# Order of the first units, 512 wide embedding and a decoder with masked condition columns in an eight-core kernel

**Profiler page.** One profiled execution on the slowest core, in us unless ns is written; L12 is line 12 of the kernel. 1 busy time (PEld: TensorE's weight loads), 2 busy tenths in 40 slices (PEclk: granted clock), 3 DMA queues, 4 the chain that ended last, 5 costly groups with the idle time before them and its releaser, 6 DMA issues.

```text
span 155.4 us, 1926 instructions; the slowest of 8 cores (148.7 to 155.4 us)
## 1 busy us (share of the span) xinstructions
PE 134.7 (87%) x650; PEld 83.1 (53%) x650; DVE 83.6 (54%) x151; ACT 55.7 (36%) x87; POOL 61.8 (40%) x74
## 2 busy tenths in 40 slices
PE   6805999998999999999698969599999959999960
PEld 3202476455356654828534647387537247677750
DVE  5016976299250100052999595894257463456883
ACT  3014400663254321064531592485319311424100
POOL 4000940042141221039374782584401699602551
PEclk9995579999999999999999999857999986999998
DMA  4999999999999999845999999999810000000033
GB/s 124 149 190 382 358 332 330 328 342 332 343 328 329 342 324 320 249 122 151 299 281 276 317 344 345 337 333 331 189 57 0 0 0 0 2 4 0 28 123 119
DMA packets 8257, 34.05 MB, mean 219 GB/s; under 512 B 1604, under 2 KB 2124, under 8 KB 7480
## 3 DMA queue, kind: packets, MB, share of 16 engines
q1 hardware_dynamic: 7132, 31.53, 65.0%
q0 software_dynamic: 576, 2.10, 4.3%
q10 hardware_dynamic: 540, 0.31, 0.7%
HBM read 32.80 MB, written 1.05 MB: 218 GB/s over the span
## 4 chain that ended last, share of the span: by engine, by line
PE 60%; DMA 17%; DVE 10%; SPq 4%; issue 3%; ACT 2%; POOL 1%; DVEq 1%; POOLq 0%
PE bank L604 19%; DMA x<-in_x 12%; PE bank L677 8%; DMA tab<-in_tab 5%; PE bank L646 5%; PE bank L647 4%; PE bank L648 4%; PE bank L627 4%; SPq L274 4%; PE bank L635 2%; PE bank L834 2%; PE bank L832 2%; PE bank L869 2%; PE bank L793 2%; DVE h L1244 2%
## 5 line engine op out<-in xcount | busy, mean ns | idle before, releaser
L998 POOL TENSOR_TENSOR ops<-tt,ops 128x512 fp32r<-128x512 f32 x8 | 13.4, 1680 | 43.0 <-ACT ops L421 43.0
L604 PE MATMUL bank<-W,xop 128*128 128x512 f32 x48 | 14.8, 462 | 1.6 <-DVE W L1277 1.6
L677 PE MATMUL bank<-ring,csta 128*32 128x480 f32 x128 | 14.9, 573 | 0.0
L646 PE MATMUL bank<-W,ops 128*128 128x512 f32 x32 | 13.9, 436 | 0.0
L604 PEld LDWEIGHTS bank<-W,xop 128*128 128x128 f32 x48 | 10.4, 225 | 5.2 <-DVE W L1277 2.4
L627 PE MATMUL bank<-hidT 128*128 128x384 f32 x16 | 11.3, 877 | 1.5 <-POOL hidT L950 1.5
L647 PE MATMUL bank<-W,ops 128*128 128x512 f32 x32 | 12.6, 394 | 0.0
L648 PE MATMUL bank<-W,ops 128*128 128x512 f32 x32 | 12.5, 390 | 0.0
L604 PE MATMUL bank<-W,zop 128*128 128x512 f32 (+1 forms) x60 | 12.5, 357 | 0.0
L1182 DVE TENSOR_TENSOR Ust<-Uf,cstb 128x120 f32<-128x120 f32 x4 | 1.7, 422 | 18.1 <-DMA cstb<-in_cstb 14.3
L967 POOL TENSOR_SCALAR ve<-mv 128x1 f32<-128x1 f32 x12 | 3.4, 287 | 20.1 <-DVE mv L1218 18.3
(11 more groups left out here) (162 smaller groups left out, 253.3 us busy)
## 6 DMA issues: line engine op xcount, KB each, us to landing
ring<-in_W_dec SPq DMA_DIRECT2D x15, 960.0 KB, 10.9
mnr<-in_mnr SPq DMA_DIRECT2D x4, 768.0 KB, 6.9
xT<-in_xT SPq DMA_DIRECT2D x2, 512.0 KB, 7.3
raw<-in_W1T SPq DMA_DIRECT2D x2, 512.0 KB, 9.8
raw<-in_W1S SPq DMA_DIRECT2D x1, 1024.0 KB, 11.4
x<-in_x SPq DMA_DIRECT2D x4, 256.0 KB, 12.6
ring<-in_W1H SPq DMA_DIRECT2D x1, 1024.0 KB, 20.6
ring<-in_mlp_W SPq DMA_DIRECT2D x1, 1024.0 KB, 23.0
```

Source lines behind the costliest of these rows:

```text
L604: last = nc.tensor.matmul(dst[:, :], op(a, c), w[:, b, c, :], start=start and n == 0, stop=stop and n == len(order) - 1)
L646: nc.tensor.matmul(TS[t][:, :], part_of[HI], W1[:, blk, HI, c, :], start=(u == 0), stop=False)
L677: last = nc.tensor.matmul(UB[m % 2][c * Q:(c + 1) * Q, 0:BANK], cond[:, k, :], piece(j)[:, c, :], start=(k == 0), stop=(k == 1))
L998: nc.gpsimd.tensor_tensor(ops[:, u % 4, LO, :], tt[:, u % 2, :], ops[:, u % 4, HI, :].bitcast(F32), ALU.subtract).then_inc(op_lo, 1)
```

**Timings so far.**

| what | value |
|---|---|
| median of 3 runs | 157.23 us (155.57 to 157.91) |
| profiled execution's own time | 157.23 us |
| its span on the slowest core, core 5 | 155.4 us |
| spans of the 8 cores | 148.7 to 155.4 us |
| mean granted TensorE clock of the cores | 0.930 to 0.973 |
| TensorE busy, products | 134.7 us (87%), 650 instructions |
| VectorE busy | 83.6 us (54%), 151 instructions |
| ScalarE busy | 55.7 us (36%), 87 instructions |
| GpSimd busy | 61.8 us (40%), 74 instructions |
| read from HBM | 32.80 MB |
| chain that ended last | PE 60%, DMA 17%, DVE 10% |

**Computes.**

```python
U = (mu @ W_dec + b_dec).reshape(B, IN_DIM + 1, K)      # K = 30, IN_DIM = 512, mu has 256 values
param = jnp.einsum('bik,kj->bij', U, V)
x = x + jnp.einsum('bsd,bde->bse', x, param[:, :-1, :]) + param[:, -1, :][:, None, :]
# second layer, all of it on the new x
h = _ln(_ln(x, pw_g[pathway_ids], pw_b[pathway_ids]), cp_g[compartment_ids], cp_b[compartment_ids])
t = _ln(x, tm_g[time_steps], tm_b[time_steps])
m, n, r = (x + _mlp_ln(state, ...)[:, None, :] for state in (memory_state, noise_state, resource_state))
s = _ln(x, ms_g[scale_type], ms_b[scale_type])
w = jax.nn.softmax(aw)
cat = jnp.concatenate([w[0] * h, w[1] * t, w[2] * m, w[3] * n, w[4] * r, w[5] * s], axis=-1)
x = x + _mlp_ln(cat, int_W1, int_b1, int_W2, int_b2, int_g, int_be)
```

**Change tried.** The decoder's weights are no longer 32 columns with the condition in the first: for each group of four features of a quadrant the condition stands in four of the 32 columns (`cond_own`), and the other columns are zero. 16 products of 120 columns take the place of four products of 480 columns for a piece, and all groups of a chunk add up in 120 columns of a bank, so that each partition holds U of its own feature and of three neighbours. VectorE keeps the own one by a mask and a sum (`pick`), and the copies into Ur and the transfer to Uf are gone. The embedding has 512 columns instead of two halves of 256, and three of its four chunks come before the last piece pair. The unit products of the T block stand ahead of the decoder. The gain tables have 16 rows instead of 64 and are loaded first, small constants come through ScalarE's queue, three clearing operations of VectorE are gone, and the number of warm-up products goes from 8 to 14. x0 is loaded in two halves, the first one right behind the last piece; the MLP's loads and its products are moved back. Cut to its core:

```diff
+TWICE = 2 * CLASSES
 
 MPIECES = 8
 PIECES = 2 * MPIECES
 BANK = P * RANK // MPIECES
+OWN = 4
+GROUPS = Q // OWN
+WIDE = OWN * RANK
...
-JOBS = ["G0", "G1", "G2", "G3", "maskA", "maskB", "G4", "CP0", "ulast", "VcT", "G5", "CP1", "G6", "CP2", "CP3", "VA",
-        "G7", "VB", "XV0", "XV1", "XV2", "XV3", "mlp1", "hT0", "hidT", "hT1", "part_mlp", "vec", "hT2",
+JOBS = ["G0", "G1", "G2", "G3", "G4", "maskA", "maskB", "G5", "G6", "CP0", "ulast", "VcT", "G7", "CP1", "CP2", "CP3",
+        "VA", "VB", "XU", "XV0", "XV1", "XV2", "XV3", "hT0", "mlp1", "hT1", "hidT", "part_mlp", "vec", "hT2",
...
+            load(sp, idx_in, (idx_oh[0:TWICE, :], d["idx_oh"][0:TWICE]))
+            load(sp, tab_in, (tab[:, 0:D], d["tab"][:, 0:D]))
+            for more in load_half(0):
+                load(*more)
+            load(sp, late_tab_in, (tab[:, D:3 * D], d["tab"][:, D:3 * D]))
             load(sp, csta_in, (csta[:, :], d["csta"]))
-            load(*first_t)
-
-            sp.wait_ge(idx_zeroed, 1)
-            load(sp, idx_in, *[(idx_oh[q * Q:q * Q + CLASSES, :], d["idx_oh"][q * Q:q * Q + CLASSES]) for q in range(2)])
-            sp.wait_ge(tab_zeroed, 1)
-            load(sp, tab_in, (tab[0:CLASSES, :], d["tab"]), (tab[Q:Q + CLASSES, :], d["tab"]))
             for more in load_half(1):
                 load(*more)
-            sp.wait_ge(sel_zeroed, 1)
-            load(sp, sel_in, (sel[0:CLASSES, :, :], d["sel"]))
-            sp.wait_ge(cpb_zeroed, 1)
-            load(sp, cpb_in, *[(cpb_raw[q * Q:q * Q + CLASSES, :], d["cp_b"]) for q in range(2)])
+            load(sp, late_tab_in, (sel[0:TWICE, :, :], d["sel"]), (cpb_raw[:, :], d["cp_b"]))
             load_piece(0)
-            load(sp, V_in, (Vraw[0:Q, :], d["V"][0:Q]),
-                 (idx_oh[3 * Q:3 * Q + 2 * CLASSES, :], d["idx_oh"][3 * Q:3 * Q + 2 * CLASSES]))
+            load(sp, V_in, (Vraw[:, :], d["V"]), (idx_oh[3 * Q:P, :], d["idx_oh"][3 * Q:P]), (idxp[:, :], d["idxp"]))
             sp.wait_ge(zeroed, 6)
             load(sp, b1_in, (rest[CLASSES:CLASSES + 1, :], d["int_b1"]))
             load_piece(1)
             load(sp, s_in, (raw_ts[S_][:, :, :], d["W1S"]))
...
+            sp.wait_ge(tabr_ready, 4)
+            sp.wait_ge(stk_oh, 1)
+            sp.wait_ge(ohr_ready, 1)
+            load(sp, x0_in[0], (x0[:, 0:2, :], d["x0"][:, 0:2, :]))
             sp.wait_ge(lop_lo, 1)
+            load(sp, mnr_in[MNR_ORDER[0]], (mnr[:, MNR_ORDER[0], :, :], d["mnr"][MNR_ORDER[0]]))
             sp.wait_ge(op_used, UNITS)
-            load(sp, mnr_in[MNR_ORDER[0]], (mnr[:, MNR_ORDER[0], :, :], d["mnr"][MNR_ORDER[0]]))
-            to_features(sp, KC - 1)
             load(sp, mnr_in[MNR_ORDER[1]], (mnr[:, MNR_ORDER[1], :, :], d["mnr"][MNR_ORDER[1]]))
             sp.wait_ge(vb_first, 1)
             load(sp, mnr_in[MNR_ORDER[2]], (mnr[:, MNR_ORDER[2], :, :], d["mnr"][MNR_ORDER[2]]))
-            sp.wait_ge(tabr_ready, 4)
-            sp.wait_ge(stk_oh, 1)
-            sp.wait_ge(ohr_ready, 1)
-            for t in range(2):
-                load(sp, x0_in[t], (x0[:, t, :], d["x0"][t]))
-            load(sp, mlp_in, (hid[:, :], d["mlp_b1"]), (vec, d["mlp_b2"]))
             wait_job(sp, "VB")
             load(sp, mnr_in[MNR_ORDER[3]], (mnr[:, MNR_ORDER[3], :, :], d["mnr"][MNR_ORDER[3]]))
+            load(sp, x0_in[1], (x0[:, 2:4, :], d["x0"][:, 2:4, :]))
...
+            load(act, csts_in, (csts[:, :], d["csts"]))
...
-            def evacuate(m):
-                act.wait_ge(dec_used, 2 * (m + 1))
-                nc.scalar.activation(Ur[:, m * BANK:(m + 1) * BANK], UB[m % 2][:, 0:BANK], ACT.Copy).then_inc(u_row, 1)
...
             def decode(j):
 
                 m, k = divmod(j, 2)
-                if k == 0 and m >= 2:
-                    pe.wait_ge(u_row, m - 1)
+                c, half = divmod(m, MPIECES // KC)
+                if m == 0:
+                    pe.wait_ge(cond_ready, 2)
+                if k == 0 and half == 0 and c >= 2:
+                    pe.wait_ge(u_picked, c - 1)
                 for n, chunks in enumerate(piece_parts(j)):
                     if n == 0:
                         pe.wait_ge(ring_in[j % SLOTS], 16 * (j // SLOTS + 1))
                     else:
                         pe.wait_ge(dec_end_in, 16)
-                    for c in range(KC)[chunks]:
-                        last = nc.tensor.matmul(UB[m % 2][c * Q:(c + 1) * Q, 0:BANK], cond[:, k, :], piece(j)[:, c, :],
-                                                start=(k == 0), stop=(k == 1))
+                    for g in range(GROUPS // 2):
+                        for q in range(QUADS)[chunks]:
+                            last = nc.tensor.matmul(UB[c % 2][q * Q:(q + 1) * Q, 0:WIDE],
+                                                    cond_own[:, k, half * GROUPS // 2 + g, :],
+                                                    piece(j)[:, q, g * WIDE:(g + 1) * WIDE],
+                                                    start=(half == 0 and k == 0 and g == 0),
+                                                    stop=(half == 1 and k == 1 and g == GROUPS // 2 - 1))
                 last.then_inc(dec_used, 1)
...
+            def embed(chunks):
+
+                pe.wait_ge(xop_lo, 2)
+                for c in chunks:
+                    pe.wait_ge(ust_ready, c + 1)
+                    for n, (u_part, x_part) in enumerate(PASSES):
+                        last = nc.tensor.matmul(XU[:, :], Uop[:, u_part, c, :], xop[:, x_part, c, :],
+                                                start=(c == 0 and n == 0), stop=(c == KC - 1 and n == 2))
+                if c == KC - 1:
+                    last.then_inc(job_ready, 1)
...
-            pe.wait_ge(zeroed, 3)
-            warm_up(4)
-            pe.wait_ge(csta_in, 16)
+            pe.wait_ge(zeroed, 1)
+            warm_up(5)
             pe.wait_ge(ohr_ready, 1)
             pe.wait_ge(tabr_ready, 2)
             gain(0)
             gain(1)
             warm_up(1)
             gain(2)
-            warm_up(3)
+            warm_up(8)
             unit_product(0)
+            gain(3)
+            unit_product(1)
+            gain(4)
+            unit_product(2)
+            masks()
+            pe.wait_ge(csta_in, 16)
 
             for m in range(MPIECES):
+                if m + 5 < UNITS:
+                    gain(m + 5)
                 if m + 3 < UNITS:
-                    gain(m + 3)
-                if m + 1 < UNITS:
-                    unit_product(m + 1)
-                if m == 0:
-                    masks()
+                    unit_product(m + 3)
+                if m == MPIECES - 1:
+                    XU = claim("XU")
+                    embed(range(KC - 1))
                 decode(2 * m)
...
-            for chunks in (range(KC - 1), range(KC - 1, KC)):
-                for half in range(2):
-                    embed(half, chunks)
             expand(0)
             class_terms(0)
+            class_terms(1)
             expand(1)
-            class_terms(1)
+            class_terms(2)
             expand(2)
-            class_terms(2)
+            class_terms(3)
             expand(3)
-            class_terms(3)
             for chunks in (MNR_ORDER[:2], MNR_ORDER[2:]):
                 for t in range(2):
                     x_product(t, chunks)
-            mlp_first()
             x_product(2)
             h_transposed(0)
-            hidden_transposed()
             x_product(3)
             first_h_product()
+            mlp_first()
             h_transposed(1)
+            h_product(1, [0])
+            hidden_transposed()
+            h_product(1, [1, 2])
             mlp_second()
-            h_product(1, [0])
+            h_product(1, [3])
             vec_sum()
...
+            def both_parts(part, dst, src):
+
+                nc.vector.tensor_copy(dst, src).then_inc(tabr_ready, 1)
                 v.wait_ge(tabr_ready, 2 * part + 1)
-                nc.vector.tensor_tensor(tabr[Q:2 * Q, c0:c1], tab[Q:2 * Q, c0:c1], tabr[Q:2 * Q, c0:c1].bitcast(F32),
-                                        ALU.subtract).then_inc(tabr_ready, 1)
-
-            tables(0, 0, D)
+                nc.vector.scalar_tensor_tensor(out=dst, in0=dst.bitcast(F32), scalar=tab_low[0:TWICE, :], in1=src,
+                                               op0=ALU.mult, op1=ALU.add).then_inc(tabr_ready, 1)
...
+            def own_columns():
+
+                v.wait_ge(csta_in, 16)
+                v.wait_ge(zeroed, 7 + GROUPS)
+                for k in range(2):
+                    nc.vector.tensor_scalar(cond_own[:, k, :, :], group_of[:, :, :], cond[:, k, 0:1], None,
+                                            ALU.mult).then_inc(cond_ready, 1)
+
+            def pick(c):
+
+                v.wait_ge(dec_used, PIECES // KC * (c + 1))
+                nc.vector.tensor_tensor(picked[:, :].rearrange("p (s r) -> p s r", r=RANK),
+                                        UB[c % 2][:, 0:WIDE].rearrange("p (s r) -> p s r", r=RANK),
```

(91 more changed lines are left out.)

321 lines of the change are left out of this document (143 added, 178 removed).

**Predicted.** TensorE-bound, busy 134.7 us of 155.4 us; 4 us at the last piece, 1 us behind it and 3 us between 70 and 110 us, less 1.5 us: 157.2 - 6.5 = 150.7 us, 8 in 10 between 146.5 and 156.0 us.

**Effect.** Change in run time: +6.8%.

| | before | changed |
|---|---|---|
| median | 157.57 us (155.57 to 158.72, 4 runs) | 167.51 us (166.22 to 169.38, 4 runs) |
| ratio | 1 | 1.068, 95% interval 1.051 to 1.086 |
| span of the profiled execution, slowest core | 155.4 us | 165.5 us |
| spans of the 8 cores | 148.7 to 155.4 us | 161.1 to 165.5 us |
| mean of the 8 cores' spans | 151.9 us | 163.6 us |

A forecast was written before the change was run, and what follows sets the result against it.

The forecast's parts named there:

- The start: Kernel start: first unit's product near 13 us instead of 20.2 us; of 7 us some 4 reach the decoder's last piece.
- The narrow products: Decoder: 512 narrow products take 18 us against 13.7 us; extra 4.5 us mostly in transfer waits, 1.5 us not hidden.
- Behind the decoder: After the decoder: no transfer of U, three embedding products instead of twenty-four, picking (about 2 us) hidden: 1 us less.
- 3 us between 70 and 110 us: x products: early x removes most of TensorE's 2.8 us idle and part of the halved clock's cost, 3 us.
- The way to the other side: Decoder: weight loads not overlapping 120-column products make it 29.5 us, 16 us more; kernel near 161 us; slower had chance 0.08.

**Why the prediction was wrong.**

The prediction was 150.7 us, with a chance of 0.74 for over 2% faster and 0.08 for slower; measured were 167.5 us against 157.6 us. It had added up 4 us from an earlier start, 1 us behind the decoder and 3 us in the x products, less 1.5 us for the decoder's narrow products.

The main cause is the new order of work, in two places that the prediction's sum had no term for. First, the weights of the x products, which ScalarE, VectorE and GpSimd sum and split, were put behind work on x and h. With that order alone put back, the stretch from the first expansion to the first transposition of h went from 29.5 to 23.8 us (23.0 us before the change). Second, the small MLP, on TensorE and with it on VectorE and ScalarE, was put behind the first H product. With it alone put back, the stretch from the first to the last transposition of h went from 29.7 to 23.8 us (24.6 us before). These two stretches make 11.5 of the 11.8 us by which the mean span of the cores grew. With both orders put back, and the gathers of the pathway rows moved back too, the kernel took 157.17 us against 156.81 us before, ratio 1.006 with an interval of 0.998 to 1.014. The decoder with masked columns, the wide embedding and the earlier start are all still in that kernel, so together they are not the loss; but together they brought no gain either.

Point by point:

- The start. "Near 13 us instead of 20.2 us" for the first unit's product: in the mean of the cores it went from 19.85 to 15.11 us, so the step held for two thirds of its size. What failed is the next one, that 4 us of it reach the last piece: the decoder's last product starts at 70.8 us, 2.1 us later than before. The prediction took TensorE to be waiting for transfers in this stretch, with room for more work. It was not: before the change it stood idle 0.6 of the 48.9 us between the first unit's product and the decoder's last. In the changed kernel that stretch takes 6.8 us more: 2.3 us for nine of the twelve embedding products, which moved in from behind, 1.1 us for the narrow products, about 1 us more for the unit products, whose first 18 us ran at a granted clock of 0.94 instead of 0.99, and 2.2 us more of idle time (1.5 us of waits for pieces of W_dec, 1.3 us of a gain product that waits for ScalarE's copies of the masks, against 0.6 us before). The transfers did not come much earlier either: the queue issued the decoder's last load at 55.7 us instead of 56.3 us in the mean of the cores, since it waits for free slots of the ring.
- The narrow products. The prediction took 18 us for the decoder's products of 120 columns against 13.7 us for those of 480, by the time of 24 products of 128 columns, and that was mis-sized. Two pieces back to back ran in 1.85 us (64 records), so 16 pieces in 14.8 us: 1.1 us more than before, not 4.5 us. The busy times say the same, 16.0 us against 14.9 us. It counted 1.5 us in the sum, so the sum was near here by luck, since two errors met: the extra was smaller than thought, and TensorE had hardly any waits in which to hide it. The load of weights does overlap; their 512 loads were busy 13.0 us beside 15.8 us of products, and the two pieces took 1.85 us in all. The Trainium skill has the same on the page "TensorEngine Tiling (Array Packing)", section "Key Properties": tiles work independently, one loading weights while another multiplies. By that rule, the trace agrees: the two busy times add up to 28.8 us, and the pieces took about 15 us.
- Behind the decoder. "1 us less" was said for the transfer of U that is gone and the embedding products that remain: it is 2.3 us less, 5.3 instead of 7.7 us from the last decoder product to the first expansion, in every kernel with the change. All of it is the embedding, whose products there fell from 3.2 to 0.9 us; but 2.3 us of them run ahead of the last piece pair now, so they were moved and not saved. The transfer of U cost TensorE next to nothing before. VectorE waited 3.89 us for it, but TensorE had other products meanwhile and waited for what came of it on three of eight cores, 0.3 us in the mean.
- "3 us between 70 and 110 us", to be gained since x comes early. This is the step that failed by most: the stretch of the x products grew by 6.4 us. The prediction read from the chain of the kernel before that x took 18.80 us from issue to landing, and took it to come early. Half of it does; the other half is issued behind the decoder as before and took 17.8 us again on core 5. What the prediction did not read is the order in which VectorE would meet it: before the change the sum with late x stood behind all weights, in the change ahead of the third block's. VectorE then stood 3.79 us, until 91.2 us, though the third block had landed at 85.2 us. GpSimd in the same way made a gain of h ahead of the second block's low part and held it back by 1.7 us; TensorE stood 3.60 us for that block. From the end of that wait on it ran at a granted clock of 0.60 for 16 us, so mostly at 1.2 GHz. The Trainium skill states the rule on the page "Trainium Architecture — The Big Picture", section "Inside one NeuronCore": each engine has an instruction stream of its own, and they meet only through semaphores. The trace agrees, with those 3.79 us: VectorE had a block of weights to sum whose data had landed, and did not pass over the sum that waited.
- The MLP. The prediction has no term for it, though the diff puts its first product from ahead of the third tile's x products to behind the first H product (94.08 us before and 111.38 us after, on core 5). Its vector is needed late, so the move looks free; but VectorE and TensorE take the last tile's h behind it in their programs. From the vector's product to the last transposition of h it takes 11.6 to 12.4 us whether the MLP stands early or late, so when the vector's product starts 18.0 us behind the first transposition instead of 11.5 us, the last tile and the end of the kernel follow. With the MLP put back that stretch was 5.8 us shorter.
- The way to the other side. "Near 161 us", by weight loads that do not overlap the narrow products, had the right side and the wrong mechanism: it added 16 us to the decoder, whose busy time grew by 1.1 us.

What stays open: how the 5.7 us of the x stretch divide over the three engines. With the late sums of x alone put back the stretch was 3.1 us shorter, with the gathers alone 2.4 us. These do not add up, and the waits show why: each of the two edits ends the same wait of VectorE for x (2.6 us in the mean before, 0.0 and 0.1 us after). With both put back, and the MLP, the stretch was 27.3 us, of which the MLP's first product takes about 1 us, and TensorE still waited 4.4 us in the mean for GpSimd's low part. With the order on ScalarE, on GpSimd and of the other sums put back too, that wait was gone and the stretch 23.6 us. GpSimd's order was not put back by itself, nor were both orders without the gathers. None of the parts of the earlier stretches was taken out by itself either: what is said of them is read from traces.

**What to carry to other kernels.**

When a diff reorders the programs of several engines, list for each engine what now stands ahead of the operation that the busiest engine waits for, and when the data of each of those arrives; a price of zero holds only for work behind everything that is waited for. A load that comes no earlier costs nothing until something urgent is put behind its consumer. An earlier start is worth what reaches the next bound stretch; here 0.3 us of nearly 5 us were left at the first expansion. Before extra work is priced as hidden, look whether the engine that does it stands idle there at all: here it did for 0.6 of 48.9 us. And a wait on one engine is worth only what the busiest engine waits for because of it.

**What the runs showed of the hardware.**

- 120 columns a product are little handicap when four quadrants of 32 columns take turns: 64 records took 1.85 us and 128 records 3.49 us on one core, so 64 more cost 1.64 us, 26 ns each. That is the price by columns of the 480 wide ones, of which 32 took 3.43 us. The 24 records of 128 columns in the MLP took 0.86 us, 36 ns each: a short burst overstates the time of one product, since its start and end count in full.
- The two losses add up almost without remainder. The x stretch was 23.8 us with the weights' order put back and the h stretch 23.8 us with the MLP put back, and both together, with the gathers, gave 23.6 and 23.9 us. The mean granted clock rose with them from 0.934 to 0.962 (0.950 before the change), without any change to what TensorE computes.
